# First stage of a graph network kernel: x loaded whole into the array of sums, one group of B moved ahead, two more buffers for B

### What does this kernel compute?

```python
# row = src, col = dst
msg_in = concatenate([x[row], x[col]], axis=-1)            # 128 + 128 features
h = relu(msg_in @ Wm1 + bm1)                               # 256
h = relu(h @ Wm2 + bm2)
messages = h @ Wm3 + bm3                                   # 128
agg = segment_sum(messages, col) / clip(count, 1)
upd = relu(concatenate([x, agg]) @ Wn1 + bn1) @ Wn2 + bn2
x = layernorm(x + (x + upd))
# second layer: x[col] @ Wd + x[row] @ Ws + weight * ww + bm, segment_max, two products, layernorm
```

### What was edited?

x is loaded whole, in five transfers that are issued at the start (groups 0, 1, 2 to 6, 7 to 11) or early (12), into the last 6400 columns of `agg_sum`. GpSimd clears the rest of that array first, in 8 pieces, and each group's part of it once TensorE has transposed the group (the last three behind the window loads). B's group 0 is made right behind A's group 1; from group 8 of A on, B follows seven groups behind, as before. B's groups 6 and 11 have buffers of their own: the half of `ga` that held x, and two of the four buffers of `a_s`, once all stores from these have landed. The small VectorE operations on the edge lists and the store of `rel_t` come four groups earlier. Not shown: semaphores of the second layer get merged names.

```diff
--- before.py
+++ after.py
@@ -46,7 +46,8 @@
 NG = -(-NB // Q)
 RB = 5
 NEAR = 2 * U
-ZEROED = 17
+PIECES = 8
+ALONE = (6, 11)
 NEAR_ROWS = Q * P
 LIVE = -(-(E - (TILES - 1) * T) // P)
 
@@ -93,6 +94,19 @@
 def rows(t, i, n=P):
 
     return t[n * i:n * i + n, :] if isinstance(i, int) else t[bass.ds(i * n, n), :]
+
+
+def b_slot(g):
+
+    if g in ALONE:
+        return RB + ALONE.index(g), 0
+    n = [k for k in range(NG) if k not in ALONE].index(g)
+    return n % RB, n // RB
+
+
+def b_uses(r):
+
+    return 16 * sum(1 for g in range(NG) if b_slot(g)[0] == r)
 
 
 def uses(count, ring, r):
@@ -163,7 +177,7 @@
 
         s_turn, s_aggr = sem("pool_turn"), sem("dve_aggr")
         s_w, s_nodes = sem("weights"), sem("node_rows")
-        s_bst = [sem(f"n0_bst{r}") for r in range(RB)]
+        s_bst = [sem(f"n0_bst{r}") for r in range(RB + len(ALONE))]
         s_g = [sem(f"l0_gather{s}") for s in range(U)]
         s_mask = [sem(f"l0_mask{s}") for s in range(U)]
         s_win = [sem(f"l0_win{s}") for s in range(U)]
@@ -177,7 +191,9 @@
             def tmp(name, shape, dt=F32):
                 return sx.enter_context(nc.sbuf_tensor(name, shape, dt))
             LAG = 7
-            RX, RA, RH = 4, 4, LAG + 2
+            RA, RH = 4, LAG + 2
+            X_LOADS = ((0, 1), (1, 2), (2, 7), (7, NG - 1), (NG - 1, NG))
+            x_load = [n for n, (g0, g1) in enumerate(X_LOADS) for g in range(g0, g1)]
             two_i = ga[0:SPAN_ROWS, 1, :, :].rearrange("p j f -> p (j f)").bitcast(I32).rearrange("p (a c) -> p a c", a=2)
             rel_s = ga[0:SPAN_ROWS, 0, 0:2, :].rearrange("p j f -> p (j f)").bitcast(BF16).rearrange("p (a c) -> p a c", a=2)
             two_first = tmp("two_first0", [SPAN_ROWS, 2])
@@ -191,14 +207,18 @@
             trails, latest, late_f = tmp("trails", [1, LATE]), tmp("latest", [1, 1]), tmp("late_f", [1, 1])
             far = tmp("far", [1, 1])
             wm1_hi, wm1_lo = tmp("wm1_hi", [P, 2 * H], F32R), tmp("wm1_lo", [P, 2 * H], F32R)
-            xb = ga[:, 2:U, :, :].rearrange("p s j f -> p (s j f)").rearrange("p (r c f) -> p r c f", r=RX, c=Q)
+            X0 = (NB + 1) * W2 - NB * P
+            xb = agg[:, X0:X0 + NB * P].rearrange("p (c f) -> p c f", f=P)
             x_hi, x_lo = tmp("x_hi", [P, RH, Q * P], F32R), tmp("x_lo", [P, RH, Q * P], F32R)
             a_s = tmp("a_s", [P, RA, Q, H])
+            b_alone = [ga[:, 2:U, :, :].rearrange("p s j f -> p (s j f)"), a_s[:, 2:RA, :, :].rearrange("p r c f -> p (r c f)")]
+            b_alone = [r.bitcast(F32R).rearrange("p (c a f) -> p c a f", c=Q, a=2) for r in b_alone]
+            bb = [bb_s[:, r, :, :, :] for r in range(RB)] + b_alone
             s_diag, s_edges, s_wm1, s_wm1_hl, s_bm1, s_ia = (
                 sem("p_" + x) for x in "diag edges wm1 wm1_hl bm1 ia".split())
             s_rel, s_mask_st, s_span, s_const, s_bias_ps = (
                 sem("p_" + x) for x in "rel_and_near mask_st span const bias_ps".split())
-            s_x = [sem(f"n0_x{r}") for r in range(RX)]
+            s_x = [sem(f"n0_x{n}") for n in range(len(X_LOADS) - 1)]
             s_ast = [sem(f"n0_ast{r}") for r in range(RA)]
             s_xt_ps, s_xh, s_xl, s_a_ps, s_b_ps, s_a, s_bh, s_bl = (sem("n0_" + x) for x in "xt_ps xh xl a_ps b_ps a bh bl".split())
             ab = [psum[:, 2 + 2 * i:4 + 2 * i, :] for i in range(3)]
@@ -211,17 +231,31 @@
 
                 return t[Q * P * g:Q * P * g + size(g) * P, :].rearrange("(p c) f -> p c f", c=size(g))
 
+            def then_b(g):
+
+                if g == 1:
+                    return [0]
+                return [g - LAG] if g > LAG else []
+
+            product_at = [pg for g in range(NG) for pg in [(0, g)] + [(1, b) for b in then_b(g)]]
+            product_at += [(1, b) for b in range(NG - LAG, NG)]
+
             def place(part, g):
 
-                if part == 0:
-                    return g + max(0, g - LAG)
-                return 2 * g + LAG + 1 if g + LAG < NG else NG + g
+                return product_at.index((part, g))
 
             def store_b(eng, g):
+                r = b_slot(g)[0]
                 eng.wait_ge(s_bl, g + 1)
-                eng.dma_start(chunk(bb_t, g), bb_s[:, g % RB, 0:size(g), :, :].rearrange("p c a f -> p c (a f)").bitcast(F32)).then_inc(s_bst[g % RB], 16)
-
-            product_at = {place(part, g): (part, g) for part in range(2) for g in range(NG)}
+                eng.dma_start(chunk(bb_t, g), bb[r][:, 0:size(g), :, :].rearrange("p c a f -> p c (a f)").bitcast(F32)).then_inc(s_bst[r], 16)
+
+            def load_x(eng, n):
+                g0, g1 = X_LOADS[n]
+                if g1 - g0 == 1:
+                    eng.dma_start(xb[:, Q * g0:Q * g0 + size(g0), :], chunk(d["x"], g0)).then_inc(s_x[n % len(s_x)], 16)
+                else:
+                    eng.dma_start(xb[:, Q * g0:Q * g1, :].rearrange("p (g c) f -> p g (c f)", c=Q),
+                                  d["x"][Q * P * g0:Q * P * g1, :].rearrange("(g p c) f -> p g (c f)", p=P, c=Q)).then_inc(s_x[n], 16)
 
             def tables_pool(pool):
                 pool.memset(diag[:, :], 0.0).then_inc(s_diag, 1)
@@ -243,10 +277,15 @@
                     (dst[:, :], d["dst"]),
                 ):
                     pool.dma_start(out, in_).then_inc(s_edges, 16)
-                rest = (NB + 1) * W2
-                for part in range(ZEROED):
-                    last = pool.memset(agg[:, part * rest // ZEROED:(part + 1) * rest // ZEROED], 0.0)
-                last.then_inc(s_diag, 1)
+                for part in range(PIECES):
+                    pool.memset(agg[:, part * X0 // PIECES:(part + 1) * X0 // PIECES], 0.0)
+
+                def cleared(g):
+                    pool.wait_ge(s_xt_ps, g + 1)
+                    at = X0 + Q * P * g
+                    return pool.memset(agg[:, at:at + size(g) * P], 0.0)
+                for g in range(NG - 3):
+                    cleared(g)
                 pool.wait_ge(s_mask_st, 16)
                 pool.wait_ge(s_rel, 3)
                 pool.wait_ge(s_bst[0], 16)
@@ -256,35 +295,39 @@
                     for part in range(2):
                         pool.dma_start(win[WIN * part:WIN * part + WIN, s, :].bitcast(F32),
                                        bb_t[bass.ds(base, WIN), H * part:H * part + H]).then_inc(s_first, 16)
+                for g in range(NG - 3, NG):
+                    last = cleared(g)
+                last.then_inc(s_diag, 1)
                 pool.wait_ge(s_ia, U)
                 for r in range(RA):
                     pool.wait_ge(s_ast[r], uses(NG, RA, r))
-                pool.wait_ge(s_xt_ps, NG)
                 pool.sem_inc(s_turn, 1)
                 for s in range(U):
+                    if s == 2:
+                        pool.wait_ge(s_bst[RB], 16)
                     for j in range(G):
                         pool.indirect_dma_start(ga[:, s, j, :], None, a_t, bass.IndirectOffsetOnAxis(
                             ap=ia[:, s, j:j + 1], axis=0)).then_inc(s_g[s], 16)
 
             def tables_sp(sp):
-                sp.dma_start(xb[:, 0, 0:size(0), :], chunk(d["x"], 0)).then_inc(s_x[0], 16)
+                load_x(sp, 0)
                 sp.dma_start(wm1[:, :].rearrange("p (a n) -> p a n", a=2),
                              d["L0_gnn_Wm1"].rearrange("(a p) n -> p a n", p=P)).then_inc(s_wm1, 16)
-                sp.dma_start(xb[:, 2, 0:size(2), :], chunk(d["x"], 2)).then_inc(s_x[2], 16)
+                load_x(sp, 3)
                 for g in range(NG):
                     sp.wait_ge(s_a, g + 1)
                     sp.dma_start(chunk(a_t, g), a_s[:, g % RA, 0:size(g), :]).then_inc(s_ast[g % RA], 16)
-                    if g >= LAG:
-                        store_b(sp, g - LAG)
+                    for b in then_b(g):
+                        store_b(sp, b)
                 for g in range(NG - LAG, NG):
                     store_b(sp, g)
 
             def tables_pe(pe):
                 def turn(g):
-                    pe.wait_ge(s_x[g % RX], 16 * (g // RX) + 16)
+                    pe.wait_ge(s_x[x_load[g] % len(s_x)], 32 if g == NG - 1 else 16)
                     at_least(pe, s_xl, g - 1)
                     for c in range(size(g)):
-                        last = pe.transpose(bank[g % 2][:, P * c:P * c + P], xb[:, g % RX, c, :], ident)
+                        last = pe.transpose(bank[g % 2][:, P * c:P * c + P], xb[:, Q * g + c, :], ident)
                     last.then_inc(s_xt_ps, 1)
 
                 def product(part, g):
@@ -309,8 +352,8 @@
                 for g in range(NG):
                     pe.wait_ge(s_xl, g + 1)
                     product(0, g)
-                    if g >= LAG:
-                        product(1, g - LAG)
+                    for b in then_b(g):
+                        product(1, b)
                     if g + 2 < NG:
                         turn(g + 2)
                     if g == NG - 1:
@@ -325,29 +368,32 @@
             def tables_act(act):
```

(54 more changed lines are left out.)

### Where does the old version spend its time?

One profiled execution on the slowest core, in us unless ns is written; L12 is line 12 of the kernel. 1 busy time (PEld: TensorE's weight loads), 2 busy tenths in 40 slices (PEclk: granted clock), 3 DMA queues, 4 the chain that ended last, 5 costly groups with the idle time before them and its releaser, 6 DMA issues. The chain is left out here.

```text
span 2206.9 us, 51175 instructions
## 1 busy us (share of the span) xinstructions
PE 2053.7 (93%) x13465; PEld 1899.0 (86%) x13465; DVE 1524.9 (69%) x3245; ACT 1048.0 (47%) x2620; POOL 1513.8 (69%) x1610
## 2 busy tenths in 40 slices
PE   8799999999999999999897789889998899999987
PEld 8699999999999999999897678778877778888876
DVE  7699999999999999999676444455444444444445
ACT  3588888888888878788565111111111111111111
POOL 4777777777777777777000777777777777777775
PEclk9899999999999999999999565565556555555556
DMA  9855555555555555555111333333333333333332
GB/s 340 286 160 157 160 158 159 160 160 159 159 160 159 159 160 158 158 158 156 48 53 41 79 83 83 83 82 83 82 83 82 83 83 83 82 83 84 83 82 61
DMA packets 183933, 272.21 MB, mean 123 GB/s; under 512 B 42131, under 2 KB 139462, under 8 KB 182342
## 3 DMA queue, kind: packets, MB, share of 16 engines
q0 software_dynamic: 63520, 156.47, 25.6%
q1 hardware_dynamic: 118518, 112.00, 17.5%
q10 hardware_dynamic: 1840, 3.09, 0.4%
HBM read 243.70 MB, written 27.69 MB: 123 GB/s over the span
## 5 line engine op out<-in xcount | busy, mean ns | idle before, releaser
L1449 POOL DMA_INDIRECT ga<-p_t,ia x782 | 743.1, 950 | 399.5 <-issue 208.4
L576 POOL DMA_INDIRECT ga<-a_t,ia x766 | 731.0, 954 | 237.1 <-issue 234.4
L1679 ACT COPY ga<-psum 128x512 f32<-128x512 f32 x196 | 114.5, 584 | 854.0 <-PE psum L1559 854.0
L798 PE MATMUL psum<-wm_hi,h_hi 128*128 128x256 f32 x1564 | 450.3, 288 | 0.6 <-DVE m_lo L1016 0.5
L799 PE MATMUL psum<-wm_lo,h_hi 128*128 128x256 f32 x1564 | 433.3, 277 | 0.0
L800 PE MATMUL psum<-wm_hi,h_lo 128*128 128x256 f32 x1564 | 432.9, 277 | 0.0
L1746 DVE TENSOR_TENSOR_SCAN ga<-rel,ga,psum 128x512 f32<-128x512 bf16 x196 | 250.1, 1276 | 192.2 <-PE psum L1550 191.2
L1568 PEld LDWEIGHTS psum<-bias,ga 128*128 128x128 f32 x1564 | 341.1, 319 | 0.3 <-issue 0.2
L1568 PE MATMUL psum<-bias,ga 128*128 128x64 f32 x1564 | 338.4, 394 | 0.0
L1550 PE MATMUL psum<-diag,ga 128*128 128x128 f32 x782 | 205.6, 414 | 103.1 <-DMA ga<-p_t,ia 103.0
L882 ACT ACTIVATE m_hi<-psum 128x512 fp32r<-128x512 f32 x391 | 233.5, 597 | 132.7 <-DVE psum L1010 122.1
(11 more groups left out here) (177 smaller groups left out, 3317.2 us busy)
## 6 DMA issues: line engine op xcount, KB each, us to landing
rel<-pen_t SPq DMA_DIRECT2D x196, 128.0 KB, 3.0
rel<-rel_t SPq DMA_DIRECT2D x192, 128.0 KB, 3.2
win<-bb_t SPq DMA_DIRECT2D x384, 64.0 KB
ga<-a_t,ia POOLq DMA_INDIRECT x782
ga<-p_t,ia POOLq DMA_INDIRECT x782
bb_t<-bb_s SPq DMA_DIRECT2D x12, 1024.0 KB, 10.4
a_t<-a_s SPq DMA_DIRECT2D x12, 512.0 KB, 6.6
bb_s<-in_x SPq DMA_DIRECT2D x49, 64.0 KB
```

The lines of the kernel that those rows point to most:

```text
L576: pool.indirect_dma_start(ga[:, s, j, :], None, a_t, bass.IndirectOffsetOnAxis(ap=ia[:, s, j:j + 1], axis=0)).then_inc(s_g[s], 16)
L798: pe.matmul(out, h1_hi[:, q, k, here], wm2_hi[:, k, :], start=(jj == 0 and k == 0), stop=False)
L1449: pool.indirect_dma_start(gp[:, s, j, :], None, p_t, bass.IndirectOffsetOnAxis(ap=ia[:, s, j:j + 1], axis=0)).then_inc(s_g[s], 16)
```

### What were the times without the change?

| | |
|---|---|
| median of 3 runs | 2213.11 us (2211.8 to 2213.53) |
| profiled execution, its own time | 2208.59 us |
| span of its profile | 2206.9 us |
| busy: PE (TensorE) | 2053.7 us, 93% |
| busy: DVE (VectorE) | 1524.9 us, 69% |
| busy: POOL (GpSimd) | 1513.8 us, 69% |
| busy: ACT (ScalarE) | 1048.0 us, 47% |
| DMA | 272.21 MB, mean 123 GB/s |

### Did it help?

The kernel needs nearly the same time, 0.16% more.

| | before | changed |
|---|---|---|
| median of 20 runs | 2210.31 us | 2213.84 us |
| ratio to before, 95% interval | | 1.0016 (1.0010 to 1.0022) |
| span of the profiled execution | 2206.9 us | 2213.7 us |

A forecast was written before the change was run, and what follows sets the result against it. It took DMA, and behind it GpSimd's order of work, to bound the kernel where the change acts. Gathers 9 us and B's last group 6 to 8 us earlier gave about 8 us: 2213.1 - 8 = 2205 us, range 2199.5 to 2211.

The forecast's parts named there:

- x is in by then: Before A's last group: x already loaded, so the queue ahead of that group's store is shorter.
- counter-case: At the start: 2.6 MB of x delays weights and edge lists, stage 2 to 3 us late, about 2215 us; slower 0.06.
- The window loads leave the path: On GpSimd before the first gather: the window loads, 11.4 us, move forward by some 14 us and off the path.
- A's last store lands in 4 to 5 us, because the queue ahead is shorter: Before the first gather: A's last store lands in 4 to 5 us, not 8.6, so the gather goes out near 49 us.
- The unused time of the first 20 us: DMA queues at the start: 205 and 267 GB/s against 412, about 3.5 MB unmoved, or 8.5 us.
- A's last group is ready at about 44 us still: End of A: as many products ahead of its last group as before, so it is ready at about 44 us still.
- More buffers for B bring its last group forward by 6 to 8 us: End of B: two more buffers take most of ScalarE's 10.5 us wait, bringing B's last group forward 6 to 8 us.
- gathers 9 us earlier: On GpSimd at the edge loop's entry: the first gather goes out near 49 us, not 58.39, 9 us earlier.
- The loop keeps the shift: Edge loop: it starts about 8 us earlier and keeps that, since its tiles run at their own pace.

### Why was the prediction wrong?

The forecast was 2205 us, 8 us faster (2199.5 to 2211); the kernel came out at 2213.84, slower than the 2210.31 us of the kernel before by a ratio of 1.0016. Two steps failed: that x would be in when TensorE asked for it, which turned the gain into a loss, and that A's last store would land in 4 to 5 us, which would have left little of the gain even so. A third was too large: B's last group was to be ready 6 to 8 us earlier, and came 2.4 us later with the stall and 3.1 to 4.3 us earlier without it.

**The main cause of the slower time: x in two transfers of 1280 KB.** Group 2 of x was in a transfer that landed 15.1 us after its issue, and TensorE stood still for 3.87 us until 16.98 us. A's last group was then ready at 52.2 us and not 44.7, the first gather went out at 64.2 us and not 58.4, and the loop's first activation came at 77.05 us and not 72.05. With the same x issued at the same time in transfers of 256 KB for groups 2 to 7, group 2 was transposed at 12.8 us, A's last group was ready at 46.75 us, the first activation came at 70.2 us, and the kernel took 2208.49 us, a ratio to before of 0.9990 (0.9980 to 0.9999). With x loaded group by group as before, and all else as in the changed kernel, it took 2209.70 us. The prediction took "x is in by then" from the sum of bytes and did not ask when each group's transfer would be complete. Its own counter-case named a start of 2 to 3 us late for the whole stage by delayed weights; the weights did come late, but only by 1.3 us (landing in 6.6 us for 5.3), and the stall was on x itself; that its time, about 2215 us, lies near the measured one is chance. The Trainium skill, page "DMA: Bandwidth & Descriptors", section "Why a DMA increments its semaphore by 16 and not by 1", says that only the full count of 16 means that all the data has landed; the trace agrees, as group 2, one of five in a transfer that landed at 16.9 us, was transposed from 16.98 us on. Whether its own bytes were there earlier no run shows.

**The stall costs more than its length.** TensorE's 3.87 us of idle time became 5.5 us at A's last group (52.2 against 46.75 us with small transfers). Products of 128x256 started about 213 ns apart behind the stall until 22.4 us and about 119 ns apart after; before the change the closer spacing came at 13.7 us, and with x in small transfers at 15.4 us. That this is where the further 1.6 us come from is read from the timelines and was not tested. The granted clock reads 1.00 in all these stretches, so that column doesn't show the two spacings; the starts do.

**"The window loads leave the path": right, and worth little.** They started at 38.6 us and not 47.0 (33.2 with small transfers). Before, GpSimd had been busy with them until 57.9 us, while A's last store had landed by about 53.3 us. Now the store was the last to come: GpSimd waited 14.89 us for it in the changed kernel, and 13.36 us with x in small transfers.

**"A's last store lands in 4 to 5 us, because the queue ahead is shorter": this step failed, and the forecast gain hung on it.** The store took 11.1 us in the changed kernel, 9.7 us with x in small transfers, and 10.3 us with x on the old schedule (8.6 before). The unused time of the first 20 us was no free gain. From 10 to 20 us the profile before had the queues at 267 GB/s and TensorE busy for 10.00 of the 10 us, and for 9.32 to 10.00 in each of the next three stretches, so TensorE, too, set when the groups came. By 50 us the kernel before had moved 2.05 + 2.67 + 4.12 + 4.02 + 4.01 = 16.9 MB, and the one with x early in small transfers 2.35 + 3.33 + 3.75 + 2.63 + 4.08 = 16.1 MB (GB/s of each stretch times 10 us). The same kernel with x group by group moved 2.04 + 2.61 + 4.14 + 3.60 + 3.88 = 16.3 MB: loading x early moved 1.0 MB more in the first 20 us and 1.4 MB less in the next 20. With x already loaded the groups of A bring only their stores, and the rate fell to 263 GB/s from 30 to 40 us, with a share of 0.75, while TensorE was busy for 9.28 of the 10 us; the time won early was given back there. On top, the window loads (4 x 128 KB and 8 x 64 KB, 1 MB) had moved ahead of A's last store; what they cost it is argued from their bytes, and they were not moved by themselves. Loading x early without the stall gave 2208.49 us and group by group 2209.70 us, which are not told apart.

That the queue ahead of this store set when the gathers went out was shown by a direct change: with x in small transfers and two stores of B (2 MB) put behind A's last store, that store landed in 4.9 us, the first gather went out at 52.9 us, the first activation came at 66.7 us, and the kernel took 2205.11 us, a ratio of 0.9965 (0.9949 to 0.9981). That is the figure that had been forecast, by an order of stores that the change did not have, and it is 5.9 us below the kernel before in the same rounds (2211.02 us), not 8.

**"A's last group is ready at about 44 us still": wrong in the changed kernel, nearly right without the large transfers.** It was 52.2 us, 46.75 with small transfers, 46.05 with the old schedule, and 45.1 with B's group 0 also back in its old place. B's group 0 ahead of A's group 2 thus cost 0.9 us here, and 2.6 us with the stall present (49.6 against 52.2 us). The same number of products ahead of a group is not the same time.

**"More buffers for B bring its last group forward by 6 to 8 us": too large, and it bounded the gain.** ScalarE's waits for B's buffers fell from 10.5 to 4.7 us in the changed kernel, but B's last group was ready at 67.8 us there, for 65.4 us before, behind the stall; with small transfers it was ready at 62.3 us, 3.1 earlier than before, and without early x and early B at 61.1 us, 4.3 earlier. Before the change TensorE had waited only 2.33 us for the first gathered rows, so gathers 9 us earlier alone were worth no more than that. With A's last store ahead of two of B's it did not wait for them at all: the loop started behind B's last group (62.6 us), and the first activation came 5.3 us earlier than before, which is about these 2.33 us and the 2.8 us by which B's last group came forward. The buffers were not taken away by themselves. The two buffers, the earlier small VectorE operations and the earlier window loads, with the schedule of x and B's group 0 as before (x still going to the array of sums), gave 2207.30 us, a ratio of 0.9977 (0.9962 to 0.9991); how that splits is open.

**"The loop keeps the shift": right.** The first activation moved by 5.0 us and the second layer's first gather by 5.1 us (1207.88 to 1213.02), from one profiled execution of each kernel. The medians moved by 3.5 us; as executions of one kernel lie over 10 us apart (2208.02 to 2218.57 us of the changed one), the two figures don't contradict each other.

### What carries over to other kernels?

A consumer waits for the end of the transfer that its piece is in, so merge loads only behind the pieces that are needed first. An idle stretch of the queues is worth filling only if the step that sets the end has fewer bytes ahead of it afterwards: count the bytes queued ahead of that step, and reorder the stores, before moving loads. When a wait is taken off the path, look at what would have ended next: here A's last store had landed 4.5 us before the window loads were all issued, and TensorE had been ready for the gathered rows 2.3 us before they came.

### What did the runs show of the hardware?

A transfer of 1280 KB issued at 1.79 us beside another of the same size landed after 15.1 us, and the other after 11.7 us; with groups 2 to 7 in transfers of 256 KB, issued from 1.79 us on, these took 8.6 us on ScalarE's queue and 8.1 us on SyncE's (medians of three each). A store of 256 KB landed after 9.7 us behind B's stores, and after 4.9 us with two of them (2 MB) put behind it. After 3.9 us of idle time early in the kernel TensorE's products of 128x256 started about 213 ns apart for another 4.6 us (17.75 to 22.4 us) and then about 119 ns apart, at a granted clock that reads 1.00 throughout.
